# Transforms of the forward pass on other chunks, and the first addition between two evictions of g

### What does this kernel compute?

```python
def reference(x, L0_conv_W):            # x [8, 512, 512, 32], W [32, 32, 32, 32]
    x = x + _L0_conv_ref(_gn(x), L0_conv_W)
    x = x + _L1_conv_ref(_gn(x))
    return x

def _L0_conv_ref(x, W):
    xf = jnp.fft.rfft2(x, axes=(1, 2))
    low = xf[:, :modes, :modes, :]
    out_low = jnp.einsum('bxyc,xycd->bxyd', low, W.astype(xf.dtype))
    out_f = jnp.pad(out_low, ((0, 0), (0, xf.shape[1] - modes), (0, xf.shape[2] - modes), (0, 0)))
    return jnp.fft.irfft2(out_f, s=(h, w), axes=(1, 2))

def _L1_conv_ref(x):
    pooled = _avg_pool3_same(x)
    grad_x = _depthwise3(pooled, kx)
    grad_y = _depthwise3(pooled, ky)
    return jnp.sqrt(grad_x * grad_x + grad_y * grad_y + EPSILON)
```

### Which lines change?

In the forward pass the transposes and second transforms are spread over other chunks (`between`): the first half's part 0 is transformed behind chunk 7 instead of chunk 8, its part 1 behind chunk 10 instead of chunk 12; its transposes stand in pairs behind chunks 8 and 9, the second half's in pairs behind chunks 11 and 12, and the whole transform of its part 0 behind chunk 13 instead of one half behind chunk 13 and one behind 14. In its tail the two small matmuls of the norm's sums stand each one transform earlier, and ScalarE's root and VectorE's inverse root stand ahead of the eviction and the patch of the last modes. In the gradient pass y of step 0 comes right behind the products of g and one of two groups of filler matmuls (`keep_busy`) is gone; VectorE adds y of step 0 between evictions 13 and 14 of g, and fills its ghost columns between 14 and 15; its low part comes ahead of the addition of step 1, and the first half of its stencil ahead of y of step 2.

```diff
--- before.py
+++ after.py
@@ -276,21 +276,20 @@
 
         def between(blk, j, transpose, transform):
 
-            if j >= HALF:
-                if blk > 0 and j == HALF:
-                    transform(blk - 1, 1)
-
-                ahead = j - HALF
-                for o in range(ahead, ahead + 1) if blk < CG - 1 else range(min(2 * ahead, HALF), min(2 * ahead + 2, HALF)):
-                    transpose(blk, o)
-                if blk == CG - 1 and j == CHUNKS - 3:
-                    transform(blk, 0, (0,))
-                if blk == CG - 1 and j == CHUNKS - 2:
-                    transform(blk, 0, (1,))
-            elif blk > 0:
-                if j == 0:
-                    transform(blk - 1, 0)
-                transpose(blk - 1, j + HALF)
+            if blk == 0 and j >= HALF:
+                transpose(0, j - HALF)
+                if j == CHUNKS - 1:
+                    transform(0, 0)
+            if blk > 0 and j < 2:
+                transpose(blk - 1, HALF + 2 * j)
+                transpose(blk - 1, HALF + 2 * j + 1)
+            if blk > 0 and j == 2:
+                transform(blk - 1, 1)
+            if blk > 0 and 0 <= j - (HALF - 1) < 2:
+                transpose(blk, 2 * (j - HALF + 1))
+                transpose(blk, 2 * (j - HALF + 1) + 1)
+            if blk > 0 and j == CHUNKS - 3:
+                transform(blk, 0)
 
         with nc.Block() as block:
             @block.sync
@@ -396,12 +395,13 @@
                 for o in range(HALF, PARTS):
                     if o < PARTS - 1:
                         transposes(CG - 1, o + 1)
-                    if o == PARTS - 1:
+                    if o == PARTS - 2:
                         pe.wait_ge(sums_in, 1)
                         nc.tensor.matmul(small[:, 0:GROUPS], ones[:], ag[:, :, 0], start=True, stop=True).then_inc(sums, 1)
+                    if o == PARTS - 1:
+                        pe.wait_ge(sums_in, 2)
+                        nc.tensor.matmul(small[:, 0:GROUPS], ones[:], v1[:], start=True, stop=True).then_inc(sums, 1)
                     last_transform(o)
-                pe.wait_ge(sums_in, 2)
-                nc.tensor.matmul(small[:, 0:GROUPS], ones[:], v1[:], start=True, stop=True).then_inc(sums, 1)
 
                 pe.wait_ge(patched, 1)
                 for s in range(MS):
@@ -437,10 +437,10 @@
                 last.then_inc(z_used, 1)
                 for o in range(HALF, PARTS):
                     turned(CG - 1, o)
+                act.wait_ge(root_in, 1)
+                nc.scalar.activation(root[:], v0[:], ACT.Sqrt).then_inc(root_done, 1)
                 act.wait_ge(modes_done, CG * WPARTS)
                 nc.scalar.activation(xs[:, :, CH:C], x_modes[:, :, CH:C], ACT.Copy).then_inc(xs_second, 1)
-                act.wait_ge(root_in, 1)
-                nc.scalar.activation(root[:], v0[:], ACT.Sqrt).then_inc(root_done, 1)
 
                 act.wait_ge(xbd_zero, 1)
                 act.wait_ge(scale_in, 1)
@@ -490,6 +490,8 @@
                 V.tensor_tensor(v1[:], tmp[:], ag[:, :, 1], ALU.add).then_inc(sums_in, 1)
                 dve.wait_ge(sums, 2)
                 V.tensor_scalar(v0[:], small[:, 0:GROUPS], EPS_GN, None, ALU.add).then_inc(root_in, 1)
+                dve.wait_ge(root_done, 1)
+                inverse_root(V, then, r0, v0, root, inv, tmp)
                 dve.wait_ge(modes_done, CG * WPARTS)
                 dve.wait_ge(xs_first, 1)
                 dve.wait_ge(xs_second, 1)
@@ -497,8 +499,6 @@
                                        m0[0:1, :, None].to_broadcast([1, GROUPS, GROUP]), -float(H * W),
                                        x_modes[0:1, 0].rearrange("r (g s) -> r g s", s=GROUP), ALU.mult, ALU.add
                                        ).then_inc(patched, 1)
-                dve.wait_ge(root_done, 1)
-                inverse_root(V, then, r0, v0, root, inv, tmp)
                 then(V.tensor_tensor(masked[:], r0[:], t["diag"][:], ALU.mult))
                 V.tensor_reduce(t["r0p"][:], masked[:], axis=AX.X, op=ALU.add).then_inc(scale_in, 1)
                 dve.wait_ge(scale_in, 1)
@@ -1011,17 +1011,16 @@
                     make_g(g)
 
                 pe.wait_ge(t["late_in"], 16 * 3)
-                for evicted in (len(banks) + 4, len(banks) + 6):
-                    pe.wait_ge(g_lo_done, evicted)
-                    keep_busy(4)
                 y(steps[0])
+                pe.wait_ge(g_lo_done, len(banks) + 4)
+                keep_busy(4)
+                ghost_columns(steps[0])
                 y(steps[1])
-                ghost_columns(steps[0])
+                gradient(steps[0], 0)
                 y(steps[2])
                 ghost_columns(steps[1])
-                gradient(steps[0], 0)
+                gradient(steps[0], 1)
                 y(steps[3])
-                gradient(steps[0], 1)
                 ghost_columns(steps[2])
                 gradient(steps[1], 0)
                 y(steps[4])
@@ -1182,13 +1181,15 @@
                         then(last)
 
                 norms()
-                for g in range(GROUPS):
+                for g in range(GROUPS - 2):
                     keep_g(g)
 
                 add_y(steps[0])
+                keep_g(GROUPS - 2)
                 ghost_columns(steps[0])
+                keep_g(GROUPS - 1)
+                low_x(steps[0])
                 add_y(steps[1])
-                low_x(steps[0])
                 ghost_columns(steps[1])
                 add_y(steps[2])
                 low_x(steps[1])
```

### Where does the old version spend its time?

One profiled execution on the slowest core, in us unless ns is written; L12 is line 12 of the kernel. 1 busy time (PEld: TensorE's weight loads), 2 busy tenths in 40 slices (PEclk: granted clock), 3 DMA queues, 4 the chain that ended last, 5 costly groups with the idle time before them and its releaser, 6 DMA issues.

```text
span 504.4 us, 19243 instructions; the slowest of 8 cores (499.6 to 504.4 us)
## 1 busy us (share of the span) xinstructions
PE 444.7 (88%) x8500; PEld 261.4 (52%) x8500; DVE 398.4 (79%) x514; ACT 335.9 (67%) x374; POOL 208.8 (41%) x189
## 2 busy tenths in 40 slices
PE   0776797896778899999999999899999999999983
PEld 0222232345765665556765556565557755555631
DVE  0777897893588859888878888689888888889665
ACT  1000112223364569988888898798998889989795
POOL 1400000000152536665556555455566555566464
PEclk9989899999879999999999999999999999999997
DMA  8999999993967756877776777676787768743235
GB/s 225 334 336 340 342 340 339 344 343 117 247 213 177 213 177 195 265 204 225 245 216 198 241 238 224 207 223 193 241 241 202 245 210 250 235 149 102 84 112 167
DMA packets 29283, 116.03 MB, mean 230 GB/s; under 512 B 6240, under 2 KB 8560, under 8 KB 26768
## 3 DMA queue, kind: packets, MB, share of 16 engines
q1 hardware_dynamic: 28816, 114.13, 72.5%
q0 software_dynamic: 384, 0.67, 0.5%
HBM read 78.47 MB, written 34.21 MB: 223 GB/s over the span
## 4 chain that ended last, share of the span: by engine, by line
PE 60%; DVE 4%; issue 3%; ACT 3%; POOL 1%; POOLq 0%; DVEq 0%; ACTq 0%
PE gps L998 45%; PE yps L976 13%; POOL ssum L917 1%; DVE gt L1156 1%; ACT phi L1061 1%; DVE xb L1120 1%; PE yps L950 1%; DVE plo L1140 1%; ACT mps L1082 1%; PE gps L935 1%; PE yps L935 0%; DVE xb L1150 0%; ACT sq L1070 0%; DVE xb L1129 0%; POOLq L849 0%
## 5 line engine op out<-in xcount | busy, mean ns | idle before, releaser
L917 POOL TENSOR_TENSOR ssum<-sq 128x512 f32<-128x512 f32 x146 | 188.4, 1293 | 156.3 <-ACT sq L1070 148.8
L1070 ACT ACTIVATE sq<-gps 128x1024 f32<-128x1024 f32 x146 | 148.2, 1019 | 40.3 <-PE gps L998 39.7
L998 PE MATMUL gps<-phi,hmat 128*32 128x512 f16 (+1 forms) x2592 | 154.1, 360 | 5.2 <-issue 2.7
L998 PE MATMUL gps<-plo,hmat 128*32 128x512 f16 (+1 forms) x2592 | 153.5, 359 | 0.1
L1120 DVE SCALAR_TENSOR_TENSOR xb<-yps,y_unscale,xb 128x1024 f32<-128x1024 f32 (+1 forms) x78 | 90.8, 1173 | 38.9 <-PE yps L976 38.9
L1140 DVE SCALAR_TENSOR_TENSOR plo<-xb,lift,phi 128x1040 f16<-128x1040 f32 (+1 forms) x80 | 98.8, 1243 | 5.4 <-ACT phi L1061 5.2
L998 PEld LDWEIGHTS gps<-plo,hmat 128*32 128x32 f16 x2592 | 70.7, 97 | 57.5 <-DVE plo L1140 0.4
L467 DVE BATCH_NORM_STATS2 bn<-xb 128x6 f32<-128x512 f32 x120 | 72.6, 678 | 31.9 <-DMA xb<-x_rows 31.9
L998 PEld LDWEIGHTS gps<-phi,hmat 128*32 128x32 f16 x2592 | 68.0, 97 | 49.4 <-ACT sq L1070 5.9
L1150 DVE SCALAR_TENSOR_TENSOR xb<-xb,mean,mps 128x1024 f32<-128x1024 f32 (+1 forms) x78 | 90.9, 1173 | 1.2 <-ACT mps L1082 1.2
L1061 ACT ACTIVATE phi<-xb,lift 128x1040 f16<-128x1040 f32 (+1 forms) x80 | 84.6, 1068 | 7.5 <-DVE xb L1129 7.5
(11 more groups left out here) (149 smaller groups left out, 193.6 us busy)
## 6 DMA issues: line engine op xcount, KB each, us to landing
xb<-x_tiles SPq DMA_DIRECT2D x72, 520.0 KB, 5.6
out_units<-xb SPq DMA_DIRECT2D x288, 113.8 KB
xb<-x_rows SPq DMA_DIRECT2D x15, 2048.0 KB, 19.9
wt_t<-w_dram SPq DMA_DIRECT2D x2, 2048.0 KB, 27.1
xb<-x_rows SPq DMA_DIRECT2D x2, 1024.0 KB, 17.2
gt<-gt SPq DMA_DIRECT2D x8, 128.0 KB, 2.4
gt<-gh SPq DMA_DIRECT2D x8, 128.0 KB, 2.4
xb<-x_strip SPq DMA_DIRECT2D x1, 520.0 KB, 5.0
```

Of the source, the lines that this page charges most:

```text
L917: nc.gpsimd.tensor_tensor(ssum[:, s.two, half * HALF_COLS:(half + 1) * HALF_COLS], sq[half][:, 0], sq[half][:, 1], ALU.add).then_inc(sum_d ...
L998: last = T.matmul(gps[half][cols, d, subs.start * GROUP * UP:subs.stop * GROUP * UP], hmat[:, v, d, near, cols], src.rearrange("p b c u -> ...
L1070: A.activation(sq[half][:], gps[half][:], ACT.Square).then_inc(sq_done, 1)
```

### What were the times without the change?

| | before |
|---|---|
| time, median of 3 runs | 506.25 us (506.06 to 509.13) |
| profiled execution | 506.17 us, its span on the slowest core 504.4 us |
| spans of the 8 cores | 499.6 to 504.4 us |
| mean granted TensorE clock | 0.971 to 0.980 |
| busy share PE, DVE, ACT, POOL | 88%, 79%, 67%, 41% |
| 142 to 150 us | PE 7.83 us busy at clock 0.65, DVE 6.92 |
| 150 to 156 us | PE 4.91, DVE 5.72 |
| 156 to 162 us | PE 4.58, DVE 4.78 |
| 162 to 170 us | PE 8.00, DVE 7.70 |
| 200 to 300 us | PE 99.58, DVE 86.52 |

### What happened to the run time?

Run time stayed within half a per cent, down by 0.49%.

The changed kernel took 506.47 us in the median, 503.71 at its fastest, against 507.68 and 505.08 for the kernel before on the same chips. The ratio is 0.9951, with a 95% interval of 0.9929 to 0.9974: about 2.5 us faster, where the forecast was 502.0 against 506.25, 4.3 us less. The medians are over all 20 executions of each kernel, while the ratio leaves out those with a die at a lower clock, six of the changed kernel's. The profiled execution took 506.97 us.

What follows compares the result with a forecast made beforehand. The prediction took TensorE, not the loads, to set the forward pass's end, and VectorE the gradient's start. Gains of 1.8 + 1.9 + 0.4 + 0.4 = 4.5 us, a little perhaps lost, gave 502.0 us, range 499.9 to 505.4.

Steps and rivals of the forecast that it cites:

- moving the transforms away from chunk 13: Forward pass: a transform and transposes leave the front of chunk 13, so TensorE begins it at 96.1 us, -1.8 us.
- Between chunk 13 and the last pieces: Forward pass behind chunk 13: eight transposes (1.2 us) and a 0.7 us wait fall away, -1.9 us.
- The tail: End of the forward pass: a sums matmul moved earlier costs 0.3 us, the earlier inverse root saves 0.7, together -0.4.
- The gradient's start: VectorE is the chain from 148 to 170 us; two waits close and two open there, about -0.4 us.
- The two waits: Gradient's start: VectorE's idling of 0.89 us for y of step 0 and 0.45 for the ghost columns closes.
- the wait of 0.6 for ScalarE's high part: Gradient's start: a wait of VectorE for ScalarE's high part opens, 0.6 us.
- The fourth: Gradient's start: a wait of VectorE for the second ghost columns opens, 0.35 us.
- the way to a slower kernel: Around y of step 1: TensorE idles, its clock halves, eleven groups double (+11 us, half hidden): 507.5 us; slower 0.05.
- The sum lasts to the end: Later gradient pass: TensorE is full, its order unchanged, so 4.5 us last, a little perhaps lost on the slowest core.
- The base: Time of the kernel before, 506.25 us, against which the forecast of 502.0 us stood.

### Why was the prediction right about the forward pass and wrong about the gradient's start?

The changed kernel was faster, as forecast, but by 0.5% (ratio 0.9951, interval 0.9929 to 0.9974) and not by 0.8%, and its median of 506.47 us lies outside the range of 499.9 to 505.4. The main cause of what was measured: the forward pass gains 4.4 us, and the gradient's start gives about 2 of them back, chiefly because TensorE idles around y of step 1 and its clock is halved right behind. Here g is the inverse transform ahead of the gradient pass, y of step n the matmuls that make the layer's output for its nth group of blocks, and the stretch is that from the first product of g to VectorE's addition of y of step 4. It took 28.5 us (median of eight cores; 26.8 before). With the two idle stretches of TensorE filled by ten matmuls that compute nothing used, the clock stayed up and it took 26.6 to 27.0.

- **TensorE, and not the loads, ends the forward pass; moving the transforms away from chunk 13, the third from the end, was forecast to bring 1.8 us.** Right. TensorE had begun chunk 13 1.77 us behind VectorE, which begins at the load; after the change it was 0.02 us behind it.
- **Between chunk 13 and the last pieces 1.9 us fall away, with the transposes and a wait.** Right: that distance went from 12.40 to 10.35 us on the core that was read.
- **The tail gains 0.4 us by the earlier sums and root, and neither VectorE's aggregation nor the weights' load stops it.** Right: from the last pieces to the mixing of the modes 15.26 us against 15.68. The mixing began at 121.5 us in the median core against 125.9, where "near 122" was forecast. With the forward part alone, cores at the full clock ended 3.0 us earlier on one chip (501.2 against 504.2) and 4.5 on another (497.9 against 502.5).
- **The gradient's start gains 0.4 us: two waits of VectorE, 0.89 and 0.45, close, and two, 0.6 and 0.35, open.** Wrong, and the term that failed. It lost 1.8: the stretch took 28.5 us for 26.8. The gradient part alone made cores at the full clock 2.5 us slower (506.7 against 504.2). The two waits closed as forecast (the 0.45 stands in the trace of the kernel before at 158.34 us, not in the row that the prediction names for it), and the wait of 0.6 for ScalarE's high part came as forecast. The fourth, for the ghost columns of step 1, was put at 0.35 and measured 2.7. Two steps behind it were wrong.
  - *The clock.* The forecast knew the two idle stretches of TensorE around y of step 1, put them at 1.4 us each (they measured 1.20 and 1.54), and kept the halved clock only as the way to a slower kernel, at 5%. It happened on all eight cores. It was mis-sized there as well: the clock was low for 3.4 us, with TensorE busy all through them, so TensorE lost 1.7 us and not 5.5, because the full clock comes back under dense work. On like cores with the gaps filled, the ghost columns came 1.2 to 1.6 us earlier and so did the end of the stretch. The granted clock is 0.50 behind a stretch in which TensorE was busy 0.90 of 3.40 us, and 1.00 again behind the dense work that follows. The Trainium skill (TensorE: Matmul & The Clock Gate, Part 1: The HAM clock gate) says that the default state is the throttled one and that activity releases it. The trace agrees with that.
  - *The order.* In TensorE's program the ghost columns of step 1 stand behind two stencil groups, which are newly ahead of them, and y of step 2, which stood ahead of them before too. VectorE still waited 1.1 us for them where the clock was kept. The two waits that open there (1.1 and 0.6) outweigh the two that closed (0.89 and 0.45), which fits a stretch that is 0.2 us longer than before on like cores with the gaps filled (26.98 against 26.77, 26.59 against 26.39), though VectorE adds y of step 0 2.3 us sooner after the first product of g. That the order accounts for this rest is argued from the waits; with the ghost columns put ahead of y of step 2 only about 0.2 us came back, at a clock of 0.81.
- **The sum lasts to the end, and a little is lost on the slowest core.** Right in kind: the median core ended 3.4 us earlier. The slowest core of the profiled execution did not, 505.2 us against 504.4. Its TensorE sat idle for 7.6 us with nothing that the profile shows to wait for, and a core that ended at 495.2 for 1.9 us:

```profile
PE yps L976 <- issue: 4.7, 7, 1.4
PE gps L998 <- issue: 2.5, 3, 1.7
...
PE yps L950 <- issue: 0.4, 1, 0.4
```

  These are the waits of that core from 146 to 480 us (total, times, longest). The slowest core of before had 5.2 us of them. They fell on other cores in the two executions and did not grow in sum (20.6 us over eight cores before, 21.1 after), so they blur the metric, and nothing shows them to be an effect of the change.
- **The base.** 502.0 us was 4.3 us off a median of 506.25 from three runs; with more runs the kernel before has 507.68. That accounts for 1.4 us of the 4.5 between forecast and median, the gradient's start (1.8 lost where 0.4 of gain was forecast) for 2.2. The rest, 0.9, was not traced; in most executions the slowest core of the changed kernel ended anywhere from 501.9 to 505.8 us.

What stays open: on cores whose clock was near 0.92 in the mean, the forward part brought only 0.4 to 1.0 us. No trace of the kernel before was at hand for such cores, but the run with the gradient part alone has the old forward pass: there the mixing began at 135.4 us in the median of its six such cores, against 132.5 in the four with the forward part alone on the same chip. So much of the gain was there at the mixing, in one execution of each, and where it goes behind it was not found. Open too is when idle stretches like these bring the halved clock. Of 24 profiled cores with this order and unfilled gaps (the whole change, the gradient part alone, the ghost columns swapped) five did not have it, all at 0.81. They are the five whose clock had come back earliest after its low at the first product of g, 3.4 to 3.9 us behind it, against 4.0 or more on the others.

### What carries over to other kernels?

Filler matmuls that look superfluous can be what keeps TensorE's clock: when some are dropped, or work is pulled ahead of them, find the new idle stretches of TensorE and ask what a halved clock would cost in the dense work right behind them (here 1.7 us of TensorE's time, 1.2 to 1.6 us of the stretch). When an engine's order is changed to close one wait, write its new program out line by line and find the operations that now stand behind more work: here the ghost columns of step 1 were hit. Compare cores whose clock went up and down alike, since the length of the low clock at the start of g alone went with a stretch of 26.2 to 26.9 us from core to core in the kernel before. A transform that can run anywhere belongs in front of a load that is still on its way, not between the last loads and the end.

### What did the runs show of the hardware?

- Two idle stretches of 1.20 and 1.54 us, with 0.25 us of matmuls between them, went ahead of a granted clock of 0.50 (1.2 GHz in place of 2.4) on all eight cores of the changed kernel. The length of one idle stretch does not tell: in the old forward pass a wait of 2.53 us for a load was not followed by a fall of the clock (core 5 of the kernel before, at 84 us), one of 2.71 us was (the same forward pass, run with the gradient part alone).
- Ten matmuls of 128 x 512, with an output that nobody reads, kept the clock at 1.00 there, and the two stencil groups fell from 1.96 and 1.70 to 1.08 us each. At the full clock they delayed nothing; at 0.81 y of step 1 came 0.4 us later (15.26 against 14.88 us behind the first product of g).
- TensorE stopped up to 2.4 us at a time in the changed kernel, and 7.6 us in all on one core, in the middle of groups of matmuls with no releaser in the profile.
